# Attention stage of a decoder layer: how split queries and keys are stacked by DMA, and how the transposed scores are clipped

### What does this kernel compute?

```python
q = (query @ Wq + bq).reshape(B, Nq, H, D).transpose(0, 2, 1, 3)       # Nq = 100, H = 16, D = 16
k = (key_value @ Wk + bk).reshape(B, Nkv, H, D).transpose(0, 2, 1, 3)  # Nkv = 361
v = (key_value @ Wv + bv).reshape(B, Nkv, H, D).transpose(0, 2, 1, 3)
attn = jnp.einsum('bhqd,bhkd->bhqk', q, k) * scale
attn = jnp.clip(attn, -CLAMP, CLAMP)                                   # CLAMP = 10000
attn = jax.nn.softmax(attn, axis=-1)
x = jnp.einsum('bhqk,bhkd->bqhd', attn, v).reshape(B, Nq, Cq)
return x @ Wo + bo
```

### What was edited?

Wq and Wk are laid out so that head 2h+c (h = 0 to 7) is in half c; the two halves of a channel's queries lie next to each other in `q_part` and now also in `q_st`, so one transfer stacks both (400 bytes in one piece instead of 200). The second half of the high keys is stacked by SyncE, not by ScalarE. SyncE's order of issues is new, and GpSimd splits the queries before the second half of the keys. VectorE clips the three banks in one instruction, over 121 rows, and `shift` waits for it once.

```diff
-        bank_st = [ctx.enter_context(nc.psum_tensor(f"bank_st{i}", [128, 512], F32)) for i in range(3)]
+        bank_st = ctx.enter_context(nc.psum_tensor("bank_st", [128, 3, 512], F32))
...
-                def spread(dst, part, slots, parts, c, done):
-                    n = part.shape[3]
+                def queries(slots, parts):
+
                     for slot in slots:
-                        row = 16 * slot
-                        heads8 = dst[row:row + 16, r, 8 * c * n:8 * (c + 1) * n].rearrange("p (h n) -> p h n", h=8)
-                        sp.dma_start(heads8, part[:, parts, c]).then_inc(done, 16)
+                        heads = q_st[16 * slot:16 * slot + 16, r, 0:NH * T].rearrange("p (h n) -> p h n", h=8)
+                        sp.dma_start(heads, q_part[:, parts].rearrange("p c n -> p (c n)")).then_inc(q_stacked, 16)
+
+                def keys(slots, parts, c):
+
+                    for slot in slots:
+                        heads = k_st[16 * slot:16 * slot + 16, r, 0:NH * S].rearrange("p (h c n) -> p h c n", h=8, c=CC)
+                        sp.dma_start(heads[:, :, c], k_part[:, parts, c]).then_inc(k_stacked, 16)
...
                 until(k_high, CC * b + 1)
-                spread(k_st, k_part, (0, 2, 5), 0, 0, k_stacked)
+                keys((0, 2, 5), 0, 0)
                 until(k_mid, CC * b + 1)
-                spread(k_st, k_part, (1, 4), 1, 0, k_stacked)
+                keys((1, 4), 1, 0)
                 until(k_low, CC * b + 1)
-                spread(k_st, k_part, (3,), 2, 0, k_stacked)
+                keys((3,), 2, 0)
                 until(q_high, b + 1)
-                for c in range(CC):
-                    spread(q_st, q_part, (0, 1, 3), 0, c, q_stacked)
+                queries((0, 1, 3), 0)
+                until(k_high, CC * (b + 1))
+                keys((0, 2, 5), 0, 1)
                 until(q_mid, b + 1)
-                for c in range(CC):
-                    spread(q_st, q_part, (2, 4), 1, c, q_stacked)
+                queries((2, 4), 1)
                 until(q_low, b + 1)
-                for c in range(CC):
-                    spread(q_st, q_part, (5,), 2, c, q_stacked)
+                queries((5,), 2)
                 until(k_mid, CC * (b + 1))
-                spread(k_st, k_part, (1, 4), 1, 1, k_stacked)
+                keys((1, 4), 1, 1)
                 until(k_low, CC * (b + 1))
-                spread(k_st, k_part, (3,), 2, 1, k_stacked)
+                keys((3,), 2, 1)
...
                 if more_than(b, 1):
+                    split_q(b + 1)
                     split_k(b + 1, 1)
-                    split_q(b + 1)
...
-            def stack_second(b, r):
-
-                after(act, st_summed, 12 * (b - 2))
-                after(act, s_summed, 8 * (b - 2))
-                act.wait_ge(k_high, CC * (b + 1))
-                for slot in (0, 2, 5):
-                    half = k_st[16 * slot:16 * slot + 16, r, 8 * S:16 * S].rearrange("p (h n) -> p h n", h=8)
-                    act.dma_start(half, k_part[:, 0, 1]).then_inc(k_stacked, 16)
...
-                    if t == 0 and more_than(b, 1):
-                        stack_second(b + 1, (b + 1) % 3)
...
-            def clip(n, c):
-                dve.wait_ge(st_summed, 3 * n + c + 1)
-                tile = bank_st[c][0:KEYS[c], 0:4 * T]
+            def clip(n):
+                dve.wait_ge(st_summed, 3 * n + 3)
+                tile = bank_st[0:KEYS[0], :, 0:4 * T]
                 dve.tensor_scalar(tile, tile, CLAMP, -CLAMP, ALU.min, ALU.max).then_inc(clipped, 1)
...
-                    for c in range(3):
-                        clip(n, c)
+                    clip(n)
...
                 if c == 0:
                     pe.wait_ge(diag_done, n + 1)
-                pe.wait_ge(clipped, 3 * n + c + 1)
-                pe.matmul(bank_st[c][0:WIDE, 0:4 * T], ones_b[:],
+                    pe.wait_ge(clipped, n + 1)
+                pe.matmul(bank_st[0:WIDE, c, 0:4 * T], ones_b[:],
...
-        return v.reshape(*v.shape[:-1], CC, NH // CC, 16).swapaxes(-1, -2).reshape(v.shape)
+        return np.moveaxis(v.reshape(*v.shape[:-1], NH // CC, CC, 16), -3, -1).reshape(v.shape)
```

More of the change, by code:

```diff
@@ L940, in stage_attention @@
         scattered = (scattered0, scattered1)
-        STACKED = 6 * CC * 16
+        Q_STACKED = 6 * 16
+        K_STACKED = 6 * CC * 16
         block = ctx.enter_context(nc.Block())
@@ L1068, in split_k @@
                 pool.wait_ge(k_high, n)
-                after(pool, k_stacked, STACKED * b)
+                after(pool, k_stacked, K_STACKED * b)
                 pool.tensor_tensor(kr[:, c], kf[:, c], k_part[:, 0, c], ALU.subtract).then_inc(k_rest, 1)
@@ L1077, in split_q @@
                 pool.wait_ge(q_high, b + 1)
-                after(pool, q_stacked, STACKED * b)
+                after(pool, q_stacked, Q_STACKED * b)
                 pool.tensor_tensor(qr[:], qf[:], q_part[:, 0], ALU.subtract).then_inc(q_rest, 1)
@@ L1211, in keys_high @@
                 act.wait_ge(k_done, n)
-                after(act, k_stacked, STACKED * b)
+                after(act, k_stacked, K_STACKED * b)
                 act.activation(k_part[:, 0, c], kf[:, c], ACT.Copy).then_inc(k_high, 1)
-            def stack_second(b, r):
-                after(act, st_summed, 12 * (b - 2))
-                after(act, s_summed, 8 * (b - 2))
-                act.wait_ge(k_high, CC * (b + 1))
-                for slot in (0, 2, 5):
-                    half = k_st[16 * slot:16 * slot + 16, r, 8 * S:16 * S].rearrange("p (h n) -> p h n", h=8)
-                    act.dma_start(half, k_part[:, 0, 1]).then_inc(k_stacked, 16)
             def turned(b):
@@ L1235, in queries @@
                 act.wait_ge(q_done, CC * (b + 1))
-                after(act, q_stacked, STACKED * b)
+                after(act, q_stacked, Q_STACKED * b)
                 act.activation(q_part[:, 0], qf[:], ACT.Copy).then_inc(q_high, 1)
@@ L1242, in exps @@
                     after(act, pv_summed, n - 1)
-                    act.activation(prob[0:KEYS[c], t % 2, c], bank_st[c][0:KEYS[c], 0:4 * T],
+                    act.activation(prob[0:KEYS[c], t % 2, c], bank_st[0:KEYS[c], c, 0:4 * T],
                                    ACT.Exp).then_inc(exp_done, 1)
@@ L1306, in _ @@
                 if b == 0:
-                    stack_second(0, 0)
                     for c in range(3):
@@ L1560, in scores @@
                 if t == 0 and pair == 0:
-                    pe.wait_ge(k_stacked, STACKED * (b + 1))
-                    pe.wait_ge(q_stacked, STACKED * (b + 1))
+                    pe.wait_ge(k_stacked, K_STACKED * (b + 1))
+                    pe.wait_ge(q_stacked, Q_STACKED * (b + 1))
                 after(pe, max_done, 2 * n + pair)
@@ L1575, in scores_t @@
                     at = h * S + KEY0[c]
-                    mm = pe.matmul(bank_st[c][0:WIDE, j * T:(j + 1) * T], k_st[:, r, at:at + WIDE],
+                    mm = pe.matmul(bank_st[0:WIDE, c, j * T:(j + 1) * T], k_st[:, r, at:at + WIDE],
                                    q_st[:, r, h * T:(h + 1) * T], start=(j == 0),
```

### What does the profiler show before the change?

How to read it: one execution, slowest core, us unless ns; L and a number is a source line. 1 busy time by engine, 2 the same in 40 slices (tenths; PEclk the granted TensorE clock), 3 DMA queues, 4 the chain that set the end, 5 groups by cost and what they waited for, 6 DMA issues and landing times. The chain is left out here.

```text
span 1580.9 us, 31778 instructions
## 1 busy us (share of the span) xinstructions
PE 1346.4 (85%) x9914; PEld 906.9 (57%) x9915; DVE 988.2 (63%) x2297; ACT 578.6 (37%) x1420; POOL 799.4 (51%) x1138
## 2 busy tenths in 40 slices
PE   3788888778954899899999899999984899999996
PEld 2456455555642566666666666666652466666664
DVE  2687977887771478787878788787873122222222
ACT  1333233323311345555555555555542111222121
POOL 3234632643435467777777777778754122222222
PEclk9999999999975799999999999999996899999999
DMA  4994000000002645555555556455541222222221
GB/s 148 287 297 116 1 1 1 0 0 1 1 1 57 88 98 108 115 115 112 121 113 121 119 118 122 95 122 112 121 105 40 44 44 47 44 46 44 47 44 23
DMA packets 180331, 128.03 MB, mean 81 GB/s; under 512 B 69010, under 2 KB 173090, under 8 KB 180194
## 3 DMA queue, kind: packets, MB, share of 16 engines
q1 hardware_dynamic: 154066, 103.35, 28.5%
q0 software_dynamic: 12304, 14.10, 5.9%
q10 hardware_dynamic: 13824, 8.88, 3.4%
HBM read 36.10 MB, written 44.83 MB: 51 GB/s over the span
## 5 line engine op out<-in xcount | busy, mean ns | idle before, releaser
L1372 DVE TENSOR_REDUCE neg_raw<-bank_s 100x2 f32<-100x722 f32 x256 | 230.4, 900 | 61.0 <-PE bank_s L1566 60.3
L1243 ACT ACTIVATE prob<-bank_st 120x400 f32<-120x400 f32 (+1 forms) x384 | 166.4, 514 | 180.1 <-PE bank_st L1585 180.1
L1907 POOL DMA_INDIRECT out<-result,target x57 | 88.2, 1547 | 266.9 <-DVE result L1881 264.0
L1383 DVE TENSOR_SCALAR bank_st<-bank_st 120x400 f32<-120x400 f32 (+1 forms) x384 | 196.6, 573 | 0.0
L751 PE MATMUL bank_l<-q_heads,k 128*100 128x192 f32 (+4 forms) x512 | 124.9, 385 | 62.9 <-DVE attn L565 49.6
L1892 DVE TENSOR_TENSOR hidden<-silu,ebank_v 128x512 f32<-128x512 f32 x57 | 39.2, 688 | 197.1 <-PE ebank_v L1816 197.1
L1566 PE MATMUL bank_s<-k_st,q_st 96*128 96x361 bf16 x512 | 126.0, 328 | 37.9 <-DMA k_st<-k_part 35.2
L751 PEld LDWEIGHTS bank_l<-q_heads,k 128*100 128x100 f32 x512 | 82.1, 178 | 112.2 <-DVE attn L565 41.4
L399 ACT ACTIVATE q_heads<-q 32x192 f32<-32x192 f32 (+3 forms) x168 | 62.1, 369 | 225.0 <-DVE q L524 210.9
L1089 POOL TENSOR_TENSOR neg_diag<-xident_b,neg_max 100x400 bf16<-100x400 bf16 x128 | 109.1, 853 | 37.5 <-DVE neg_max L1377 34.9
L1816 PE MATMUL ebank_g<-expert_w,rows_t 128*128 x228 | 110.0, 606 | 1.1 <-DVE rows_t L1872 0.8
(11 more groups left out here) (207 smaller groups left out, 2725.3 us busy)
## 6 DMA issues: line engine op xcount, KB each, us to landing
slot_rows<-empty SPq DMA_DIRECT2D x9, 2967.0 KB, 28.2
k_st<-k_part SPq DMA_DIRECT2D x288, 90.2 KB
q_st<-q_part SPq DMA_DIRECT2D x384, 25.0 KB
kv<-in_ctx_t SPq DMA_DIRECT2D x32, 270.8 KB
k_st<-k_part ACTq DMA_DIRECT2D x96, 90.2 KB
expert_w<-in_w SPq DMA_DIRECT2D x16, 512.0 KB, 3.9
rows<-slot_rows SPq DMA_DIRECT2D x57, 129.0 KB, 2.0
residual<-in_w SPq DMA_DIRECT2D x16, 256.0 KB, 4.4
```

The source lines that it names most:

```text
L1243: act.activation(prob[0:KEYS[c], t % 2, c], bank_st[c][0:KEYS[c], 0:4 * T], ACT.Exp).then_inc(exp_done, 1)
L1372: dve.tensor_reduce(neg_raw[:, h:h + 2], bank_s[0:T, :, 0:S], AX.X, ALU.max, negate=True).then_inc(max_done, 1)
L1383: dve.tensor_scalar(tile, tile, CLAMP, -CLAMP, ALU.min, ALU.max).then_inc(clipped, 1)
```

### What were the times without the change?

| | before |
|---|---|
| median of 3 runs | 1582.55 us (1576.52 to 1588.09) |
| profiled execution, its own time | 1582.76 us |
| its span | 1580.9 us |
| PE, DVE, ACT, POOL busy in the span | 85%, 63%, 37%, 51% |
| stretch 500 to 1160 us (attention): PE busy | 602.35 of 660 us |
| the same: DVE, ACT, POOL busy | 509.52, 344.05, 475.00 us |
| the same: mean share of the 16 DMA engines, granted clock of PE | 0.56, 0.96 |
| issues of `k_st` by SyncE, by ScalarE | 288, 96 |
| issues of `q_st` by SyncE | 384 |

### What was predicted before the run?

The prediction took attention to be bound by TensorE, idle mostly waiting for stacked keys behind SyncE's issues. 1582.5 - 37 (that wait) - 4 (clip) + 7 (new waits) is about 1548 us, range 1533 to 1566.

### Did it help?

The kernel now needs 2.4% less time.

The changed kernel takes 1543.9 us (median of 4 runs, 1540.94 to 1544.65), the kernel before beside it 1581.23 us: a ratio of 0.9757, 95% interval 0.9718 to 0.9796, or 37.3 us less.

What follows compares the result with a forecast made beforehand.

Steps and rivals of the forecast that it cites:

- The wait goes, -37 us: TensorE's wait for the last stacked key before each batch's first scores, 36.6 us in 28 waits, nearly all goes: -37 us.
- the last thing it makes, at about 852.2, needs one issue behind it and no longer five: GpSimd makes queries first, so its last piece, at about 852.2, has one SyncE issue behind it instead of five.
- The batch of 19.8 us and the chain of 16.4 us: Attention batches of about 19.8 us; after the change some 18.5 us, of which stacking takes about 16.4, so it doesn't bind.
- The clip, -4 us: One VectorE clip takes about 1.4 us for 1.53 in three pieces; perhaps 4 of TensorE's 10.5 us of clip waits go.
- The +7 us of new waits: Shorter batches leave VectorE, some 80% busy, less slack; some 7 us come back as waits for maxima and clips.
- One queue for all transfers, the way to a slower kernel: All transfers in one queue: if landing takes 6.5 us instead of 3.2, about 1602 us; slower by over 1% 0.03.

### Why was the prediction right in its main term, and where it wasn't?

The main cause of the outcome, 1581.2 to 1543.9 us: TensorE's wait for the stacked keys at the first scores of each batch, 36.6 us in 28 waits, fell to 0.9 us, because SyncE issues six query transfers a batch and no longer twelve, and these issues, 0.6 us each, stand in a loop that runs once a batch: the scores, the high queries of a later batch behind them, the issues that stack these, and the next scores, which wait for the last of them. It was shown from both sides. With the six query transfers alone (and the layout of the heads that they need) in the kernel before, 1545.0 us; with twelve transfers put back into the changed kernel, 1658.9 us, and 1652.9 us when the twelve moved the same 400-byte pieces as the six.

- **The wait goes, -37 us: right in cause, and right in size partly by luck.** The prediction said that the last transfer was late by SyncE's chain of issues, that twelve issues behind the high queries would end 2.7 us earlier than fifteen, and that this is more than the mean wait. The part from the first query issue to the last key issue went from 10.9 to 8.3 us, 2.6 us less, and the wait went. But 36.6 us was the idle time of weight loading; the matmuls stood idle for 31.4 us of it. Between the first and the last high queries, over the same 6598 matmuls, 34.5 us went: 30.0 us of idle time and 4.5 us of busy time. The prediction had no term for the second. In the kernel before TensorE's granted clock was 0.60 or 0.79 behind five of the waits, and the way to the high queries took 8.0 to 8.5 us for 6.6; in the changed kernel that never happened. How much of the 34.5 us is the clock's no run shows apart; the five ways are together 7.9 us longer.
- **The step that failed: "the last thing it makes, at about 852.2, needs one issue behind it and no longer five".** The prediction counted GpSimd's new order as a part of the mechanism. With the old order put back the changed kernel took 1541.2 us, no more than the 1543.9 with the new one, and the kernel before with six query transfers and its old orders took 1545.0 us. With the old order put back SyncE was, in all but nine turns, still busy with the issues of the high parts when GpSimd's mid queries got ready, so with six query transfers the number of issues is enough and the order is worth nothing. What it would be worth with twelve wasn't tried.
- **The batch of 19.8 us and the chain of 16.4 us: mis-sized.** The prediction took 19.8 us for the kernel before, some 18.5 us for the changed one and 16.4 us for the chain of stacking in it. The 19.8 us was one interval between two scores; 31 turns show 20.8 us before and 19.7 us after. The chain was counted from the high keys. The loop that closes runs from the scores through the high queries: 6.6 us, then the issues, then 3.1 us until the scores, 20.7 us before and some 18.1 us after. That it wouldn't bind again held, with some 1.7 us to spare.
- **The clip, -4 us: not resolved, and its reason wrong.** The prediction read 10.5 us as TensorE's waits for clips. One clip takes 1.406 us for 1.53 us. With three clips in the changed kernel the time was 1545.7 us, and with one clip alone in the kernel before the ratio was 0.998 (0.9954 to 1.0006). That is 7 us less to 1 us more, so 4 us aren't excluded. But the 10.5 us were idle time of weight loading, some 0.2 us each, while the matmuls ran on: no matmul of a shift waited for a clip in either kernel. They only changed their label, from VectorE to "issue" (4.4 to 16.2 us).
- **The +7 us of new waits: mostly not there.** The weight loads' waits for maxima went from 13.5 to 14.4 us and those for exponentials, of which the prediction didn't speak, from 25.1 to 29.4 us; for maxima the matmuls idled 2.0 and 2.4 us. The total of 1548 us was 4 us too high.
- **One queue for all transfers, the way to a slower kernel: didn't happen.** The prediction feared that a landing of 6.5 us for 3.2 would make 1602 us. With the high keys of the second half left on ScalarE's queue the kernel took 1545.0 us, and 1543.9 us with all on SyncE's. In a turn of the kernel with twelve transfers on one queue the last issue ended 3.10 us ahead of the scores that waited for it, and 3.05 us before. But the loop is steep on its other side: with 18 issues behind the high queries, where the kernel before had 15 and the changed one 12, the kernel is 5% slower than before.

The Trainium skill says under "DMA: Bandwidth & Descriptors", Rules for kernel authors, that spreading DMAs over several issuing engines gives no bandwidth and only saves the sequencer's issue time. The runs agree: two issuing engines (1545.0 us) brought nothing over one (1543.9 us) once the issue time had slack. Where it had none, each turn grew with it. The same section of the Trainium skill advises to coalesce many small transfers into one large one, which holds here for the number of issues; the size of the pieces, 200 or 400 bytes, made 6 us of some 1655, which the intervals don't tell apart.

### What carries over to other kernels?

Where a queue issues many small transfers each turn and the first consumer waits for the last of them, count the issues behind the last input that gets ready inside the loop, at their measured duration, and add the landing and the way back to that input: if this sum comes near the length of a turn, each issue costs at least its full time in every turn, and below it nothing. Take the length of a turn over several turns. And look for a wait of a group under its other names before calling it gone: splitting or merging the instruction waited for can merely move it from one releaser to "issue". Before pricing a wait of weight loading, see whether the matmuls idle at it too: here they did at the keys (31.4 of 36.6 us) and not at the clips (none of 10.5 us).

### What did the runs show of the hardware that was not expected?

- An issue of SyncE costs about the same whatever it moves: medians of 598 ns for 128 pieces of 200 bytes, 591 ns for 128 of 400 bytes, 614 ns for 64 of 400 bytes, and for the keys' 128 pieces of 722 bytes 553 ns in the kernel before and 591 ns in the changed one. Single ones took up to 2.3 us.
- A long wait in front of TensorE can cost more than itself. In the kernel with twelve transfers, after a gap of 3.7 us, the granted clock was 0.57 over the next 4 us, which is mostly the lower of its two levels (1.2 of 2.4 GHz), two score matmuls took 0.75 us for 0.48, and the way to the high queries 8.16 us for 6.63. But the length of the gap alone doesn't decide it: in the kernel before the clock stayed at 1.00 after one gap of 2.6 us and fell to 0.79 over the next 8.1 us after one of 2.4 us. The Trainium skill, "TensorE: Matmul & The Clock Gate", Part 1, says that the chip halves TensorE's clock or not by how busy it has lately been; the levels seen here agree.
- Over the attention (500 to 1110 us) the granted clock was 0.97 in the changed kernel, 0.96 before and 0.89 with twelve transfers of 200-byte pieces.
